# Last block: two narrow units share a slot of the part ring, and the tail's norms stand later

### What does this kernel compute?

```python
# third sublayer, its end: 16 heads of 128 channels, gated
o = os.transpose(1, 0, 2, 3).reshape(Bs, Ls, H * DV)
o = o * gate
return o @ Wo
...
# fourth sublayer: 16 routed experts (176 wide, top 4) and one shared (352 wide)
def _glu_ffn(x, gate_up, down):
    gu = x @ gate_up.T
    g, u = jnp.split(gu, 2, axis=-1)
    return jax.nn.silu(g) * u @ down.T
scores = jax.nn.softmax(x @ gate_weight.T, axis=-1)
topk_weight, topk_idx = jax.lax.top_k(scores, TOP_K)
y = jnp.zeros_like(x)
for e in range(N_EXPERTS):
    w_e = jnp.sum(jnp.where(topk_idx == e, topk_weight, 0.0), axis=-1)
    y = y + w_e[:, None] * _glu_ffn(x, gate_up_weights[e], down_weights[e])
y = y + _glu_ffn(x, shared_gate_up, shared_down)
```

### What was edited?

In the second and third pass two successive units share one slot, the even one in its left half, the odd one in its right; `place` gives slot and half, `used_ahead` how many units TensorE must have used before ScalarE may write a unit's high part. The norms, the first weight tiles and the statistics stand at other places in the programs of ScalarE, VectorE and GpSimd, and head 6 of the third pass of the output projection stands ahead of the statistics of job 2. TensorE's program is untouched.

```diff
@@ -2852,14 +2852,28 @@
         def low_part(eng, raw, parts, done):
             return eng.tensor_tensor(parts[1], raw, parts[0].bitcast(F32), ALU.subtract).then_inc(done, 1)
 
+        def place(units, p, n):
+
+            if p == 0:
+                return n % W_RING, slice(0, width(p))
+            v = units * (p - 1) + n
+            return (units + v // 2) % W_RING, slice(v % 2 * width(p), (v % 2 + 1) * width(p))
+
+        def used_ahead(units, p, n):
+
+            if p == 0:
+                return n - W_RING + 1
+            v = units * (p - 1) + n
+            return units - W_RING + v // 2 + 1 if v < 2 * W_RING else units + v - 2 * W_RING + 1
+
         def out_source(p, n):
-            parts = out_parts[(LH * p + n) % W_RING]
-            return gated[:, n, cols_of(p)], [q[:, 0:width(p)] for q in parts]
+            b, cols = place(LH, p, n)
+            return gated[:, n, cols_of(p)], [q[:, cols] for q in out_parts[b]]
 
         def sum_source(p, i):
             rows = slice(0, TILE_ROWS[i])
-            parts = sum_parts[(NTILE * p + i) % W_RING]
-            return mids[rows, TILES[i], cols_of(p)], [q[rows, 0:width(p)] for q in parts]
+            b, cols = place(NTILE, p, i)
+            return mids[rows, TILES[i], cols_of(p)], [q[rows, cols] for q in sum_parts[b]]
 
         def sp_program(sp):
             def load_tile(i):
@@ -3017,9 +3031,8 @@
             act.activation(w_o_high[:, c, :], w_o_raw[:, c, :], ACT.Copy).then_inc(o_high, 1)
 
         def act_out_part(act, p, n):
-            u = LH * p + n
-            if u >= W_RING:
-                act.wait_ge(out_used, u - W_RING + 1)
+            if LH * p + n >= W_RING:
+                act.wait_ge(out_used, used_ahead(LH, p, n))
             raw, parts = out_source(p, n)
             act.activation(parts[0], raw, ACT.Copy).then_inc(out_high, 1)
 
@@ -3055,7 +3068,7 @@
                 elif u < W_RING:
                     act.wait_ge(w_turned, NTILE)
                 else:
-                    act.wait_ge(sum_used, u - W_RING + 1)
+                    act.wait_ge(sum_used, used_ahead(NTILE, p, n))
                 if n < ST:
                     act.wait_ge(up_taken, AT[n, p > 0] + 1)
                 else:
@@ -3089,25 +3102,23 @@
                     act.wait_ge(linear.gated, LH)
                 out_part(0, n)
             for n in range(LH):
-                if n == 13:
-                    tail.act_norm(act, 0)
-                if n == 14:
-                    tile_high(0)
-                if n == 15:
-                    tail.act_norm(act, 1)
                 out_part(1, n)
             for n in range(LH):
                 if n == 1:
+                    tail.act_norm(act, 0)
+                if n == 2:
+                    tile_high(0)
+                if n == 3:
+                    tail.act_norm(act, 1)
+                if n == 5:
                     tail.act_high(act, 0)
-                if n == 4:
+                if n == 8:
                     tail.act_high(act, 1)
-                if n == 8:
+                if n == 12:
                     tile_high(1)
-                if n == 13:
-                    tail.act_norm(act, 2)
-                if n == 14:
-                    tile_high(2)
                 out_part(2, n)
+            tail.act_norm(act, 2)
+            tile_high(2)
             silu(0, 0)
             tail.act_high(act, 2)
             tile_high(3)
@@ -3140,9 +3151,9 @@
             for p in range(len(PASSES)):
                 for n in range(W_RING - 2 if p == 0 else 0, NTILE):
                     sum_part(p, n)
-                    if p == 1 and n in (14, 18):
-                        last.act_end(act, (14, 18).index(n))
-                    if p == 2 and n == 14:
+                    if p == 1 and n in (18, 22):
+                        last.act_end(act, (18, 22).index(n))
+                    if p == 2 and n == 18:
                         last.act_end(act, 2)
             last.act_end(act, 3)
 
@@ -3191,10 +3202,10 @@
             out_low(2, 0)
             out_low(2, 1)
             tail.dve_low(dve, 0)
+            out_low(2, 6)
             tail.dve_first(dve, 2, out_used, 2 * LH)
             tail.dve_low(dve, 1)
             tail.dve_second(dve, 2)
-            out_low(2, 6)
             tile_low(1)
             tail.dve_shift(dve, 2)
             out_low(2, 9)
@@ -3232,24 +3243,24 @@
                     next(steps)
             for n in range(W_RING - 2, NTILE):
                 sum_low(0, n)
-            sum_low(1, 1)
-            sum_low(1, 3)
+            for n in (1, 3, 5):
+                sum_low(1, n)
             last.dve_first(dve, 0, sum_used, NTILE)
-            sum_low(1, 5)
             last.dve_first(dve, 1, sum_used, NTILE)
             sum_low(1, 7)
+            sum_low(1, 9)
             last.dve_take(dve, 0, tail.x_fixed)
-            sum_low(1, 9)
+            sum_low(1, 11)
             last.dve_take(dve, 1, tail.x_fixed)
+            for n in range(13, NTILE, 2):
+                sum_low(1, n)
+            for n in (1, 3, 5):
+                sum_low(2, n)
+            last.dve_first(dve, 2, sum_used, 2 * NTILE)
+            sum_low(2, 7)
+            sum_low(2, 9)
+            last.dve_take(dve, 2, tail.x_fixed)
             for n in range(11, NTILE, 2):
-                sum_low(1, n)
-            sum_low(2, 1)
-            sum_low(2, 3)
-            last.dve_first(dve, 2, sum_used, 2 * NTILE)
-            sum_low(2, 5)
-            sum_low(2, 7)
-            last.dve_take(dve, 2, tail.x_fixed)
-            for n in range(9, NTILE, 2):
                 sum_low(2, n)
             last.dve_first(dve, 3, sum_used, 3 * NTILE)
             last.dve_take(dve, 3, tail.x_fixed)
@@ -3272,8 +3283,8 @@
 
             for n in range(3, 13):
                 out_low(1, n)
-                if n in (4, 5):
-                    tail.pool_first(pool, n - 4)
+                if n in (5, 6):
+                    tail.pool_first(pool, n - 5)
                 if n in (8, 11):
                     tail.pool_second(pool, (8, 11).index(n))
             for n in range(LH):
@@ -3290,9 +3301,9 @@
             for p in (1, 2):
                 for n in range(0, NTILE, 2):
                     sum_low(p, n)
-                    if p == 1 and n in (2, 4):
-                        last.pool_first(pool, n // 2 - 1)
-                    if p == 2 and n == 2:
+                    if p == 1 and n in (4, 6):
+                        last.pool_first(pool, n // 2 - 2)
+                    if p == 2 and n == 4:
                         last.pool_first(pool, 2)
             last.pool_first(pool, 3)
 
```

### Where does the old version spend its time?

How to read it: one execution, slowest core, us unless ns; L and a number is a source line. 1 busy time by engine, 2 the same in 40 slices (tenths; PEclk the granted TensorE clock), 3 DMA queues, 4 the chain that set the end, 5 groups by cost and what they waited for, 6 DMA issues and landing times.

```text
span 1053.6 us, 19069 instructions
## 1 busy us (share of the span) xinstructions
PE 1005.2 (95%) x6781; PEld 791.8 (75%) x6781; DVE 771.9 (73%) x1568; ACT 678.2 (64%) x1245; POOL 541.2 (51%) x455
## 2 busy tenths in 40 slices
PE   7999999999999988799999999999999999999997
PEld 5334333467788887698988989889898788888996
DVE  5899999556677845899998999889866374334843
ACT  4588888766554447888888888888645353333454
POOL 3351410114069552889898898898424001447543
PEclk9999999999999998899999999999999999999999
DMA  3543443123134201543244233431401124555100
GB/s 96 91 79 58 81 66 65 55 87 115 61 108 115 39 1 36 176 165 107 96 143 159 101 106 132 138 123 67 147 10 42 46 62 119 145 153 160 63 21 21
DMA packets 83627, 96.21 MB, mean 91 GB/s; under 512 B 29913, under 2 KB 68525, under 8 KB 81485
## 3 DMA queue, kind: packets, MB, share of 16 engines
q1 hardware_dynamic: 82800, 94.05, 31.6%
q10 hardware_dynamic: 732, 0.95, 0.3%
HBM read 82.29 MB, written 1.41 MB: 79 GB/s over the span
## 4 chain that ended last, share of the span: by engine, by line
PE 52%; DVE 10%; POOL 4%; ACT 3%; DMA 3%; issue 3%; DVEq 2%; POOLq 0%; ACTq 0%
PE late_bank L65 8%; PE late_bank L66 7%; PE late_bank L67 7%; PE gold_bank L65 3%; PE lin_pair L65 3%; DVE lin_conv_k L2342 3%; PE lin_pair L67 3%; PE lin_pair L66 3%; PE gold_bank L67 3%; PE lin_pair L1883 3%; PE gold_bank L66 3%; DMA s_raw_w_o<-query_norms 2%; PE lin_pair L1969 2%; DVE lin_conv_q L2342 2%; PE s_sum L65 1%
## 5 line engine op out<-in xcount | busy, mean ns | idle before, releaser
L761 ACT ACTIVATE attn_probs<-attn_rows_k 128x512 f32<-128x512 f32 x256 | 138.9, 595 | 23.5 <-PE attn_rows_k L605 19.0
L605 PE MATMUL attn_rows_k<-attn_q_stack,attn_k_stack 50*128 50x512 f32 x256 | 93.9, 445 | 0.0
L3171 DVE TENSOR_TENSOR late_mids<-late_mids,late_bank 128x512 f32<-128x512 f32 (+1 forms) x50 | 34.3, 686 | 77.6 <-PE late_bank L67 74.6
L872 DVE TENSOR_REDUCE attn_row_max<-s_sum 128x1 f32<-128x1024 f32 x62 | 75.6, 1220 | 10.8 <-PE attn_rows_q L589 5.1
L618 PE MATMUL attn_ctx<-attn_probs,attn_v 128*32 128x256 f32 x1024 | 81.5, 391 | 0.2
L872 DVE TENSOR_REDUCE attn_row_max<-attn_rows_q 128x1 f32<-128x1024 f32 x62 | 75.8, 1223 | 5.8 <-PE attn_rows_q L589 4.1
L65 PE MATMUL late_bank<-net_x_part_low,late_w_T 128*128 128x512 f32 (+1 forms) x192 | 77.9, 406 | 0.0
L3271 POOL TENSOR_TENSOR late_mids<-late_mids,late_raw_w_T_last 128x512 f32<-128x512 f32 x22 | 29.9, 1378 | 92.2 <-DMA late_raw_w_T_last<-top_weights 92.2
L66 PE MATMUL late_bank<-net_x_part_low,late_w_T 128*128 128x512 f32 (+1 forms) x192 | 76.1, 396 | 0.0
L67 PE MATMUL late_bank<-net_x_part_low,late_w_T 128*128 128x512 f32 (+1 forms) x192 | 76.0, 396 | 0.0
L1628 POOL TENSOR_TENSOR gold_mids<-gold_mids,s_later 128x512 f32<-128x512 f32 x32 | 51.9, 1658 | 45.7 <-DMA s_later<-gold_weights 45.7
(11 more groups left out here) (493 smaller groups left out, 3527.2 us busy)
## 6 DMA issues: line engine op xcount, KB each, us to landing
s_raw_w_o<-query_norms SPq DMA_DIRECT2D x16, 1024.0 KB, 4.9
lin_mix<-decay_sums SPq DMA_DIRECT2D x16, 512.0 KB, 5.8
lin_q_dec<-decay_sums SPq DMA_DIRECT2D x16, 512.0 KB, 7.0
s_later<-gold_weights SPq DMA_DIRECT2D x16, 256.0 KB, 3.8
attn_k_stack<-s_part SPq DMA_DIRECT2D x30, 128.0 KB, 3.5
s_raw_ring<-in_L_ffn_Wg SPq DMA_DIRECT2D x12, 256.0 KB, 2.8
s_raw_ring<-in_L_ffn_Wu SPq DMA_DIRECT2D x12, 256.0 KB, 3.0
attn_k_stack<-s_part SPq DMA_DIRECT2D x33, 64.0 KB, 2.3
```

What stands on the lines that cost most here:

```text
L605: pe.matmul(out, k_stack[rows, h % SLOTS, t * P:(t + 1) * P], q_stack[rows, h % SLOTS, :], start=True, stop=True).then_inc(scored_k, 1)
L761: act.activation(probs[:, (2 * k + odd) % PB, side * HALF:(side + 1) * HALF], ring_bank(("exped", 4 * k + n + 1)), ACT.Exp).then_inc(exped, 1)
L872: dve.tensor_reduce(row_max[h % 2][:, tile:tile + 1], ps_tile[tile_bank(n)][:, :], axis=AX, op=ALU.max)\
```

### What were the times without the change?

| what | value |
|---|---|
| time, median of 3 runs | 1052.38 us (1052.37 to 1059.02) |
| the profiled execution's own time, and its span | 1055.35 us, 1053.6 us |
| PE busy | 1005.2 us, 95% of the span |
| DVE, ACT, POOL busy | 771.9, 678.2, 541.2 us |
| PE waits for the low part of `late_down_T` (output projection) from POOL | 1.5 us, 3 times, the longest 0.8 |
| PE waits for the low part of `late_w_T` (final sum) from POOL | 1.8 us, 2 times, the longest 0.9 |
| first and last start of the output projection's matmuls | 759.1 and 811.4 us |
| first and last start of the final sum's matmuls | 972.1 and 1046.7 us |

### What happened to the run time?

The kernel needs nearly the same time, 0.38% less.

Over 20 runs each, the changed kernel took 1052.86 us (median) and the kernel before 1056.67 us; the ratio is 0.9962, with a 95% interval of 0.9946 to 0.9977. That is 0.0038 x 1056.67 = 4.0 us less, with an interval of 2.4 to 5.7 us. The three times that were known of the kernel before (1052.37 to 1059.02) had their median at the low end of what it does: its 20 runs reach from 1052.37 to 1065.59.

A forecast was written before the change was run, and what follows sets the result against it. The prediction took TensorE as the limit in the stretch touched, with only its waits to win back. From 1052.4 us it took 2.1 for the final sum and 0.1 for the output projection: 1050.2 us, range 1048.2 to 1051.6.

The forecast's parts named there:

- TensorE bounds the stretch, and only its waits can be won: In the stretch the change touches: TensorE busy 16.00 of 16.00 us from 1014 to 1030 us, nothing removed from any engine.
- The final sum loses 2.1 us at the heads of its two narrow passes, and both losses go: Final sum, heads of second and third pass: gaps behind GpSimd's power cost TensorE 1.06 us each; eight slots remove both.
- The output projection gains 0.1 us: Output projection, 16 heads: almost nothing expected; head 6 may add 0.2 us, earlier splits save 0.3, net 0.1 gained.
- head 14, behind the first norm and the first weight tile on VectorE, would start TensorE at the same moment: Output projection: head 14's low part on VectorE ends near 795.3 us and starts TensorE there, whatever it saved before.
- the 0.3 us that the prediction allowed for earlier splits: Output projection: earlier splits may save 0.3 us, set against 0.2 us that head 6 ahead of the statistics may add.
- The wait of 0.82 us at head 3 of the third pass stays: Output projection, third pass: GpSimd's power for job 2, ending at 799.9 us, still stands ahead of head 3.
- The way to slower: Output projection: job 2's statistics behind head 6 and the norm behind sixteen parts delay the first gated tile 3 us; time 1053.3.
- The base: Whole kernel: the time before the change, taken as 1052.4 us, from which the forecast gains were subtracted.

### Why was the prediction wrong?

The main cause of the gain is a longer lookahead together with an order that uses it. ScalarE may write eight narrow units ahead of TensorE, so that VectorE and GpSimd split several of them before a pass begins. The norms stand behind more of these parts, and TensorE waits less for GpSimd behind the heads of the narrow passes. In two profiles of each kernel the last block took 294.5 and 295.5 us before, 291.5 and 291.4 us after. The output projection and the last two passes of the final sum, which repeat to 0.1 us, took 3.7 us less; with the shared slots alone they took 1.9 us less, and the moved norms and powers on top of them brought the other 1.9. By time, the kernel with the shared slots alone was 0.9969 of before (0.9949 to 0.9989), with the moved norms and powers alone, in a ring of four, 1.0124 (1.0102 to 1.0147), and with both 0.9962 (0.9946 to 0.9977). The times alone don't tell both from the slots alone; the stretches do.

- **TensorE bounds the stretch, and only its waits can be won: right.** The gate products took 160.6 us in every profile, and the end behind the last matmul 6.9.
- **The final sum loses 2.1 us at the heads of its two narrow passes, and both losses go: right in mechanism, a little small.** They went wholly: the last two passes took 35.9 us in three profiles with the whole change, one of them with a part held in the output projection, against 38.4 before. The size was 2.5 us, since the first matmul behind a gap is followed only after 0.22 us in place of 0.12: two gaps of 1.18 us in place of 0.12, and four such steps. The slots alone gain 1.5 of the 2.5; a step of 0.4 us is left in each pass at unit 4, behind GpSimd's power. With the power ahead of unit 6 in place of unit 4 it is gone.
- **The output projection gains 0.1 us: wrong, it gained 1.2 (52.4 to 51.2, in two profiles each).** The step that failed is that head 14, behind the first norm and the first weight tile on VectorE, would start TensorE at the same moment whatever was saved before. It started 35.7 us behind head 0 of the first pass, and 36.2 before. The reading took the end of that chain as a fixed time. But the chain runs through GpSimd, whose powers stood between ten parts, and GpSimd was the engine without idle time: from 783.65 to 793.32 us it did ten parts and four powers of about 0.7 us each, and it could start only when the first pass was done. In the changed kernel it starts 2.6 us earlier in relation to the stretch, its last power for these norms begins 32.0 us behind head 0 in place of 32.8, and head 12 comes 0.85 us earlier. With head 3 held back until the end of the first pass, and all else changed, that power began at 33.0 us, head 12 came at 34.5 us and the stretch took 52.2 us. The early start doesn't do it alone: with the shared slots and the old order GpSimd started as early, but stood idle for 1.62 us ahead of its first power, in place of 0.92, and the stretch took 52.1 us. So the 0.3 us that the prediction allowed for earlier splits is what the slots gave; that the moved norms would add 0.9 us to it was not in the sum.
- **The wait of 0.82 us at head 3 of the third pass stays: half wrong.** 0.48 us stayed. GpSimd's power still stands ahead of it, but by the timelines VectorE comes to the statistics sooner, since heads 0 and 1 of the third pass are split from 790.7 on with heads 14 and 15. With the slots alone the wait was 0.8 us, so here it is the moved norms on top of the slots that pay.
- **The way to slower, that statistics behind head 6 and a norm behind all sixteen parts delay the power and the first gated tile by 3 us: it exists, but only with four slots.** There TensorE waited 3.67 us for GpSimd at head 3 and the output projection took 64.0 us. With eight slots head 6 is there in time, and the power began 39.0 us behind head 0 in place of 40.1.
- **The base: mis-sized, and this alone put the forecast time out.** The sum started from a median of 1052.38 us over three runs; over 20 runs the kernel before has 1056.67. The forecast gain of 2.2 us, taken from that, gives 1054.5 us, above the range of 1048.2 to 1051.6. The gain was forecast as 2.2 us and measured as 4.0 (2.4 to 5.7); the terms as measured, 1.2 and 2.5, add up to 3.7.

### What carries over to other kernels?

A wait that seems pinned by a chain behind another engine is pinned only if that chain's own start is: follow it back to the engine that has no idle time in it, and ask when that engine could begin, and what then holds it up next. Where the lookahead of a ring is what lets a helper engine work into the pass before, halving the slot for half-wide units costs no memory and no instruction (both traces hold 19069). Moving work later on an in-order engine and lengthening the ring belong together: the order that gains 1.9 us of the last block with eight slots loses 11 us of it with four. And a median of three runs is a weak base for a range of 3.4 us when 20 runs of the same kernel reach from 1052.4 to 1065.6.

### What did the runs show of the hardware that was not expected?

One subtraction of VectorE, of the same form (128 x 512, both inputs in SBUF), takes 0.68 us or up to 1.78 us. VectorE in the changed kernel's first pass of the final sum:

```profile
969.97 1.78 DVE L2853 TENSOR_TENSOR late_natural_low<-late_mids,late_natural_low 128x512 fp32r<-128x512 f32 x1
...
976.76 0.68 DVE L2853 TENSOR_TENSOR late_natural_low<-late_mids,late_natural_low 128x512 fp32r<-128x512 f32 x1
```

GpSimd's multiplications over the same stretch, of the same kernel:

```profile
969.58 3.32 POOL L3282 TENSOR_TENSOR late_mids<-late_mids,late_raw_w_T_last 128x512 f32<-128x512 f32 x2
973.22 3.08 POOL L3282 TENSOR_TENSOR late_mids<-late_mids,early_lin_w_v 128x512 f32<-128x512 f32 x2 [0.32 <-DMA early_lin_w_v<-top_weights]
977.09 3.21 POOL L3282 TENSOR_TENSOR late_mids<-late_mids,late_raw_w_T_last 128x512 f32<-128x512 f32 x2 [0.79 <-DMA late_raw_w_T_last<-top_weights]
```

The subtraction of 1.78 us ran under GpSimd's multiplications, the one of 0.68 began at 976.76 where GpSimd was idle (976.30 to 977.09). The Trainium skill, in SBUF — State Buffer, section "SBUF: two separate sides", says that VectorE with two SBUF inputs and GpSimd reading SBUF take one shared port pair under an exclusive lock, so that the later one is blocked for the whole instruction; the trace agrees with that rule, 0.68 against 1.78 us. In the run with head 3 of the output projection held it was GpSimd that came off worse once: two subtractions of VectorE took 0.68 us each (973.75 and 974.36) under a pair of multiplications that took 4.21 us. These collisions fall in the first pass of the final sum, where GpSimd still multiplies by the router's weights as they land. A loss of TensorE there came and went between profiles: 71.9 us for the whole sum without any, 72.7 and 72.9 us with 0.8 and 1.0, and in the kernel before 74.5 and 75.6 us for the same program. That these losses are caused by the collisions was not tried.

In the run with the moved places alone TensorE's clock fell behind its long wait. By stretch (the granted clock stands behind POOL's column):

```profile
800.00:804.30 4.30, 0.67 (x6) 0.47 (x4) 1.87 (x7) 0.83 (x2) 1.40 (x3) 1.00 0.00 0
804.30:806.60 2.30, 2.26 (x15) 2.26 (x16) 0.31 (x1) 1.23 (x3) 1.37 (x2) 0.79 0.00 0
806.60:808.00 1.40, 1.40 (x9) 1.40 (x8) 1.33 (x5) 0.10 (x1) 0.00 (x0) 0.50 0.00 0
808.00:809.60 1.60, 1.60 (x10) 1.47 (x9) 1.07 (x5) 0.42 (x1) 0.29 (x1) 0.67 0.44 140
809.60:812.00 2.40, 1.34 (x11) 1.25 (x11) 0.00 (x0) 0.65 (x2) 2.40 (x4) 1.00 0.23 70
```

In 800.0 to 804.3 us TensorE was busy for 0.67 us; in 804.3 to 806.6 it was granted 0.79, then 0.50, which is the 1.2 GHz level, and from 809.6 on again full speed. From 805.63 to 809.16 us 17 matmuls followed each other after 0.21 us on the mean, in place of 0.12, so TensorE came through heads 3 to 6 about 1.5 us later. By the timeline that cost nothing here: the next head, head 7, had to wait for GpSimd all the same. GpSimd's part stood behind a power, the power behind VectorE's work from 806.29 to 809.2, and this behind ScalarE, which went on at 805.35, before the matmuls slowed down.

```profile
805.35 0.42 ACT L3024 ACTIVATE late_down_T<-s_gated 128x256 fp32r<-128x256 f32 x1 [4.23 <-PE late_bank L67]
...
810.75 0.39 PE L65 MATMUL late_bank<-late_down_T 128*128 128x256 f32 x1 [1.06 <-POOL late_down_T L2853]
```
